# Banded scores on halves of the array, cross-attention values on column quarters, outputs turned back

### What does this kernel compute?

```
# banded: 32 heads, window 8
s = (q @ k^T) * scale, weighted by the local mask;  p = softmax(s);  y = p @ v;  x += y @ proj_w + proj_b
# cross: 16 heads
q = qdq(x) @ qdq(wq) + bq;  k, v = split(ctx @ wkv + bkv)
p = softmax(q @ k^T / sqrt(32));  o = p @ v;  x += qdq(o) @ qdq(wp) + bp
```

### Which lines change?

In the banded stage a pair of groups (2j and 2j+1) is scored together: for each block, the first group's heads use rows 0 to 63 of the array and the second's rows 64 to 127, each into its own bank. In the cross stage the values (32 columns of one head) become the stationary side and the probabilities of a head (256 queries) the moving side; four heads write four quarters of the output's partitions. A strip of zeros with one column of ones, shifted by j, is the stationary side of further matmuls that gather the sums of the probabilities in one bank. ScalarE copies the outputs and the sums to SBUF, TensorE transposes them back, and VectorE normalises a whole tile of 128 queries at once.

```diff
-            def scores(i, g):                       # pe_banded
-                j, half = divmod(g, 2)
-                if not (isinstance(i, int) and i == 0 and g < 2):
-                    pe.wait_ge(st.scores_done, i * 8 + (g - 1))
-                o = ps[:, g % 2, 0:NBLK * WIDE]
-                pe.matmul(o, ident_b, outside, start=True, stop=False)
-                for b in range(NBLK):
-                    last = pe.matmul(o[:, b * WIDE:(b + 1) * WIDE],
-                                     QBD[:, g * NBLK + b, :, :].rearrange("p h q -> p (h q)"),
-                                     bKT[:, j, BLK * b:BLK * b + WIDE], start=False, stop=b == NBLK - 1)
-                last.then_inc(st.scores_full, 1)
+            def scores(i, j):
+                if not (isinstance(i, int) and i == 0 and j == 0):
+                    pe.wait_ge(st.scores_done, i * 8 + 2 * j)
+                for half in range(2):
+                    pe.matmul(ps[:, half, 0:NBLK * WIDE], ident_b, outside, start=True, stop=False)
+                for b in range(NBLK):
+                    for half in range(2):
+                        r = slice(64 * half, 64 * half + 64)
+                        last = pe.matmul(ps[:, half, b * WIDE:(b + 1) * WIDE],
+                                         QBD[r, (2 * j + half) * NBLK + b, :, :].rearrange("p h q -> p (h q)"),
+                                         bKT[r, j, BLK * b:BLK * b + WIDE], start=False, stop=b == NBLK - 1)
+                        if b == NBLK - 1:
+                            last.then_inc(st.scores_full, 1)
...
-                    if now:
-                        scores(i, u)
+                    if now and u % 2 == 0:
+                        scores(i, u // 2)
...
-            def values(i, par, u):                  # pe_cross
-                t, j = divmod(u, KT_D)
-                if t == 0:
-                    pe.wait_ge(st.probs_ready, i * 8 + (2 * j - 6))
-                first = i == 1
-                if u % 2 == 0 and not (first and t == 0):
-                    pe.wait_ge(st.pv_done, i * 4 - 5 + u // 2)
-                for h in range(4):
-                    c = (4 * (j % 2) + h) * (DH0 + 1)
-                    for k in range(TT):
-                        last = pe.matmul(ps[:, 6 + j // 2, c:c + DH0 + 1], cPT[:, k, 4 * j + h, t * P:(t + 1) * P],
-                                         cV[par][k][:, 4 * j + h, :], start=(k == 0), stop=(k == TT - 1))
+            def values(i, par, j):
+                pe.wait_ge(st.probs_ready, i * 8 + (2 * j - 6))
+                if j == 0 and i > 1:
+                    pe.wait_ge(st.pv_done, 2 * (i - 1))
+                if j == 0 and i > 3:
+                    pe.wait_ge(r["logits_ready"], i - 3)
+                if j == 2:
+                    pe.wait_ge(st.out_kept, 2 * i - 1)
+                rows = [slice(DH0 * h, DH0 * (h + 1)) for h in range(4)]
+                for k in range(TT):
+                    for h in range(4):
+                        last = pe.matmul(ps[rows[h], 6, (j % 2) * T:(j % 2 + 1) * T], cV[par][k][:, 4 * j + h, 0:DH0],
+                                         cPT[:, k, 4 * j + h, :], start=(k == 0), stop=(k == TT - 1))
+                for k in range(TT):
+                    for h in range(4):
+                        last = pe.matmul(ps[rows[h], 7, 0:T], strip[:, DH0 - 1 - j:2 * DH0 - 1 - j], cPT[:, k, 4 * j + h, :],
+                                         start=(j == 0 and k == 0), stop=(j == KT_D - 1 and k == TT - 1))
                 if j % 2 == 1:
                     last.then_inc(st.pv_full, 1)
+
+            def turn_back(i, t):
+                if t == 0:
+                    pe.wait_ge(st.out_kept, 2 * i)
+                    for n in range(TT):
+                        pe.transpose(ps[:, 7, n * P:(n + 1) * P], SUMS[:, n * P:(n + 1) * P], ident)
+                else:
+                    pe.wait_ge(st.pv_done, 2 * i - 1)
+                for j in range(KT_D):
+                    last = pe.transpose(ps[:, 6, j * P:(j + 1) * P], OF[:, j, t * P:(t + 1) * P], ident)
+                last.then_inc(st.out_full, 1)
...
-                    if behind:                      # step of pe_cross, u = 2 to 5
+                    if behind and u < 4:
                         values(i, before, u)
+                    elif behind:
+                        turn_back(i, u - 4)
...
-                if behind:                          # after top(i)
-                    values(i, before, 6)
...
-                    values(i, before, 7)            # ahead of turn_out(i, 0)
...
+            def keep_out(i, half):                  # act_cross
+                act.wait_ge(st.pv_full, 2 * i - 1 + half)
+                last = act.copy(OF[:, 2 * half:2 * half + 2, :], ps[:, 6, :].rearrange("p (j q) -> p j q", j=2))
+                if half == 1:
+                    last = act.copy(SUMS, ps[:, 7, 0:T])
+                last.then_inc(st.out_kept, 1)
...
-            def normalise(i, t, half):              # dve_cross
-                dve.wait_ge(st.pv_full, i * 4 - 3 + (2 * t + half))
-                o = ps[:, 6 + half, 0:8 * (DH0 + 1)].rearrange("p (h d) -> p h d", h=8)
-                ch.done(dve.reciprocal(crinv, o[:, :, DH0]))
-                ch.done(dve.tensor_tensor(cOn[t][:, half * D // 2:(half + 1) * D // 2].rearrange("p (h d) -> p h d", h=8), o[:, :, 0:DH0],
-                                          crinv.rearrange("p (h o) -> p h o", o=1).to_broadcast([P, 8, DH0]), ALU.mult))
+            def normalise(i, t):
+                dve.wait_ge(st.out_full, 2 * i - 1 + t)
+                if t == 0:
+                    ch.done(dve.reciprocal(crinv.rearrange("p t j h -> p t h j"),
+                                           ps[:, 7, 0:T].rearrange("p (t h x) -> p t h x", t=TT, h=4)[:, :, :, 0:KT_D]))
+                heads = crinv[:, t, :, :].rearrange("p j (h o) -> p (j h) o", o=1)
+                ch.done(dve.tensor_tensor(cOn[t].rearrange("p (h d) -> p h d", h=NH0), ps[:, 6, :].rearrange("p (h d) -> p h d", h=NH0),
+                                          heads.to_broadcast([P, NH0, DH0]), ALU.mult))
                 dve.sem_inc(st.pv_done, 1)
```

More of the change, by code:

```diff
@@ L306, in __init__ @@
         self.pv_done = sem("cross_pv_done")
+        self.out_kept = sem("cross_out_kept")
+        self.out_full = sem("cross_out_full")
         self.on_ready = sem("cross_on_ready")
@@ L460, in decoder @@
         cV[1][1] = area(scr, 14080, NH0, DH0 + 1)
+        OF, SUMS = cPT[:, 0, 0:KT_D, :], cPT[:, 0, KT_D, :]
+        strip = sb("sum_strip", [P, 2 * DH0])
         QF = area(W, 17968, T)
@@ L491, in decoder @@
         negtop = small[:, 208:240].rearrange("p (t h) -> p t h", t=TT)
-        crinv = small[:, 240:248]
+        crinv = small[:, 32:64].rearrange("p (t j h) -> p t j h", t=TT, h=4)
         bmax = small[:, 22:30]
@@ L1557, in step @@
                         if behind:
-                            pe.wait_ge(st.pv_done, i * 4 - 2)
+                            pe.wait_ge(st.pv_done, 2 * i - 1)
                         route_logits(i, 0)
@@ L1670, in step @@
                     key_high(i, 0)
+                if st.has(i, "values"):
+                    keep_out(i, 0)
                 if late:
@@ L1674, in step @@
                     query_high(i, 1)
+                if st.has(i, "values"):
+                    keep_out(i, 1)
+                if ahead:
                     key_high(i, 1)
@@ L1813, in step @@
                     query(i, 0)
-                if behind:
-                    normalise(i, 0, 0)
                 if ahead:
@@ L1824, in step @@
                         query(i, 1 + u // 5)
-                    if behind and u == 3:
-                        normalise(i, 0, 1)
+                    if behind and u in (4, 6):
+                        normalise(i, u // 6)
                     if ahead and u in (3, 7):
@@ L1831, in step @@
                 if behind:
-                    normalise(i, 1, 0)
                     quantise_out(i, 0)
@@ L1836, in step @@
                     key_low(i, 3)
-                if behind:
-                    dve.wait_ge(st.pv_full, i * 4)
                 if routed:
                     take_logits(i - 3)
-                if behind:
-                    normalise(i, 1, 1)
                 if after:
@@ L1908, in pool_cross @@
             ch.fresh()
[L1909 to L1912, removed]
+            ch.done(pool.memset(strip[:, :], 0.0))
+            ch.done(pool.memset(strip[:, DH0 - 1:DH0], 1.0))
             for k in range(2):
```

### What does the profiler show before the change?

The page is one execution under the profiler, slowest core; times in us unless marked ns, Lnnn a source line. Parts: engine busy times, 40 slices in busy tenths (PEclk is TensorE's granted clock), DMA queues, the critical chain, the costliest instruction groups (busy, mean ns, idle before and its releaser), DMA issues.

```text
span 2377.3 us, 37309 instructions
## 1 busy us (share of the span) xinstructions
PE 2061.2 (87%) x12393; PEld 1598.3 (67%) x12408; DVE 1730.5 (73%) x2715; ACT 1182.3 (50%) x2150; POOL 686.5 (29%) x892
## 2 busy tenths in 40 slices
PE   6999998834799999999489999941999999999997
PEld 4666555512368778777377888930788888888885
DVE  4687888887836666656367776531899999999996
ACT  2444444423543333333233434331788888888884
POOL 1022222125410011000321221105255555545553
PEclk9999999866999999999799999755999999999998
DMA  5000000007000000000443333065033143143110
GB/s 228 1 2 9 9 9 9 11 17 270 10 14 14 13 13 13 13 14 13 76 99 85 77 86 81 2 272 172 23 145 145 44 153 138 40 157 137 39 49 5
DMA packets 85467, 160.70 MB, mean 68 GB/s; under 512 B 39482, under 2 KB 64314, under 8 KB 81152
## 3 DMA queue, kind: packets, MB, share of 16 engines
q1 hardware_dynamic: 68448, 113.75, 15.6%
q0 software_dynamic: 11312, 35.55, 4.2%
q10 hardware_dynamic: 5616, 10.23, 1.5%
HBM read 98.51 MB, written 33.18 MB: 55 GB/s over the span
## 4 chain that ended last, share of the span: by engine, by line
PE 71%; DVE 13%; POOL 4%; issue 4%; ACT 4%; DMA 1%; SPq 1%; DVEq 0%; ACTq 0%; POOLq 0%; PEldq 0%; another core or an unknown queue 0%
PE ps L689 22%; PE ps L2410 9%; PE ps L2412 9%; PE ps L2411 9%; PE ps L1122 5%; PE ps L1433 4%; PE ps L1144 2%; PE ps L2405 1%; PE ps L1417 1%; POOL sorted_rows L2294 1%; PE ps L1133 1%; PE ps L1445 1%; PE ps L695 1%; DVE small L543 1%; ACT W L1232 1%
## 5 line engine op out<-in xcount | busy, mean ns | idle before, releaser
L2524 DVE TENSOR_TENSOR ring<-W,ring 128x1024 fp32r<-128x1024 f32 x390 | 469.4, 1250 | 31.8 <-ACT ring_last L2484 22.1
L2484 ACT CAST ring<-W 128x1024 fp32r x390 | 397.5, 1052 | 124.7 <-PE ps L2412 114.6
L689 PE MATMUL ps<-scr,W 128*128 128x256 f32 (+1 forms) x1408 | 336.9, 384 | 12.0 <-DVEq L1773 2.6
L689 PEld LDWEIGHTS ps<-scr,W 128*128 128x128 f32 (+1 forms) x1408 | 248.6, 186 | 53.4 <-issue 9.6
L689 PE MATMUL ps<-W,scr 128*128 128x512 f32 x512 | 245.9, 625 | 11.1 <-DVEq L830 4.4
L2410 PE MATMUL ps<-ring,rows_turned 128*128 128x512 f32 x546 | 217.0, 398 | 6.4 <-DVE ring L2524 6.4
L2412 PE MATMUL ps<-ring,rows_turned 128*128 128x512 f32 x546 | 214.5, 393 | 0.0
L2411 PE MATMUL ps<-ring,rows_turned 128*128 128x512 f32 x546 | 214.3, 392 | 0.0
L2568 POOL TENSOR_SCALAR scr<-scr,cst 128x512 f32<-128x512 f32 x38 | 142.6, 3752 | 197.5 <-ACT scr L2467 195.0
L689 PEld LDWEIGHTS ps<-W,scr 128*128 128x128 f32 x512 | 96.5, 199 | 119.3 <-issue 108.5
L556 POOL TENSOR_TENSOR small<-small 128x2 f32<-128x2 f32 x120 | 30.7, 256 | 474.5 <-DVE small L549 468.1
(11 more groups left out here) (306 smaller groups left out, 4427.1 us busy)
## 6 DMA issues: line engine op xcount, KB each, us to landing
W<-in_w SPq DMA_DIRECT2D x16, 2048.0 KB, 12.3
W<-in_wo SPq DMA_DIRECT2D x8, 2048.0 KB, 17.4
sorted_rows<-scr POOLq DMA_DIRECT2D x1, 10062.0 KB, 44.3
rowb<-sorted_rows ACTq DMA_DIRECT2D x39, 256.0 KB, 2.7
query_rows<-q_high SPq DMA_DIRECT2D x64, 128.0 KB, 3.0
key_rows<-k_high SPq DMA_DIRECT2D x64, 128.0 KB, 3.2
W<-in_w_qkv SPq DMA_DIRECT2D x2, 3072.0 KB, 11.6
W<-in_ctx_t SPq DMA_DIRECT2D x8, 512.0 KB, 3.7
```

What stands on the lines that cost most here:

```text
L689: last = pe.matmul(o, w(k), x(k), start=(k == 0), stop=(k == KT_D - 1))
L2484: act.copy(ring[slot][:, 0, :], chunk_of_weights(off[c >= UPS], c)).then_inc(ex["chunk_high"], 1)
L2524: dve.tensor_tensor(ring[slot][:, 1, :], chunk_of_weights(off[c >= UPS], c), ring[slot][:, 0, :].bitcast(F32), ALU.subtract).then_inc(ex[" ...
```

### What were the times without the change?

| what | value |
|---|---|
| time, median of 3 | 2378.87 us (2378.33 to 2386.05) |
| profiled execution, its time | 2379.13 us |
| profiled execution, its span | 2377.3 us |
| busy over the span | PE 87%, PEld 67%, DVE 73%, ACT 50%, POOL 29% |
| chain that ended last, by engine | PE 71%, DVE 13%, POOL 4%, issue 4%, ACT 4% |
| chain, by line | banded scores (L1122) 5%, cross values (L1433) 4% |
| one banded step, 816.70 to 873.90 us | PE 55.80 us busy, DVE 35.33, ACT 22.12, granted clock 1.00 |
| cross stage, 1250 to 1310 us | PE 58.04 us busy, DVE 45.25, ACT 23.90, granted clock 0.97 |

### What was expected?

TensorE was taken to set the pace in the banded stage, busy 55.80 of 57.20 us per step. Minus 40 us there and minus 5 us in the cross stage gave 2334 us, range 2306 to 2362.

### What happened to the run time?

Faster: a run takes 1.6% less time than it did.

| | before | after |
|---|---|---|
| time, median of 4 runs each | 2382.46 us (2378.33 to 2389.57) | 2345.24 us (2341.97 to 2346.25) |
| ratio to before, 95% interval | | 0.9838 (0.9809 to 0.9868) |
| profiled execution, span | 2377.3 us | 2344.4 us |
| banded stage, first mask matmul to first scaling matmul of the cross stage | 468.7 us | 442.5 us |
| cross stage, from there to the first matmul of the routing plan | 440.8 us | 434.5 us |

The change is faster by 1.6%: 38.6 us by the ratio, 37.2 us by the medians. In the profiled executions the span is 32.9 us shorter: 26.2 us in the banded stage and 6.3 us in the cross stage. TensorE's busy time, however, fell by 43.9 and 36.2 us. So in this pair of traces the first stage kept 60% of what TensorE saved, the second 17%.

The account below looks back on a forecast made before the run.

Parts of the forecast that it names:

- A banded pass costs its weight load, and halves overlap.: Banded scores: 118 ns passes, bound by loading 128 stationary columns, fall to 65 to 75 ns on alternating halves; about 46 us saved.
- Writing both score banks at once gives back 6 us.: Banded stage: writing both score banks at once may cost 6 us of the saving, leaving minus 40 us.
- Column quarters overlap over 256 columns.: Cross stage values: 32 passes over 256 columns on column quarters take about 2.0 us a group, four groups 8 us.
- the strongest way to a slower kernel: Cross quarters do not overlap (3.4 us a group, about 6 us more per step), half-height loads queue: 2425 us; slower 0.06.
- In the cross stage, TensorE's part is a wash and about 1 us per step is won behind it, 5 us in all.: Cross stage: TensorE's 10.3 us on the chain become 10.4 us; VectorE loses one normalisation, about 1 us per step; minus 5 us.
- the tail of the last batch: End of the cross stage: a longer tail, with three ScalarE copies per batch, gives back some of the gain; no separate size.

### Why was the prediction right in its time, and where its steps missed?

The prediction said 2334 us, within 2306 to 2362, and faster; measured were 2345.24 us against 2382.46 us, a ratio of 0.9838 (0.9809 to 0.9868). The main cause of the gain is that the banded scores alternate between the lower and the upper 64 rows of the array, so that the weight loads of two halves overlap: 32 passes took 1.92 us instead of 3.44 us. With the same passes in an order that does not alternate, 32 took 3.29 us and the kernel was slower than before (ratio 1.0157, 1.0137 to 1.0177). Alternating the rows also alternates the PSUM bank that is written; no run takes the two apart, but passes on column quarters that write one bank overlapped too (16 passes over 256 columns in 0.86 to 1.00 us). With the banded part alone the kernel took 0.9876 (0.9851 to 0.9901) of the time before. That the time came out within 11 us of the forecast is in part luck, as two errors worked against each other: the banded stage gave back some 16 us more than forecast, and the cross stage gained more than the traced pair shows, by a path that the prediction had counted as a loss.

Step by step:

- **A banded pass costs its weight load, and halves overlap.** Right. A pass took 107.5 ns with 48 moving columns, and the cross values' passes with 33 columns took as long (1.71 us for 16). In halves without alternation a pass took 103 ns, with it 60 ns; 65 to 75 ns had been forecast. The saving on the scores is 48.6 us (47.5 ns times 1024), forecast 46 us. The forecast came so close because its 118 ns for a pass before, read from busy time, was about 10 ns too high, and its 65 to 75 ns for the new pass were too high by about as much. The Trainium skill's page "TensorE: Matmul & The Clock Gate", section "LDWEIGHTS (loading the stationary operand)", says that a load's time goes by its columns and not its rows, 1/1.2 ns for each; by that an estimate for 128 columns is 107 ns at any height. The trace agrees: passes on the same rows start 112 ns apart on 128 rows and 111 to 113 ns apart on 64 rows, where alternated ones start in twos 6 to 8 ns apart.
- **Writing both score banks at once gives back 6 us.** This step failed, in its size and in its cause: TensorE's wait for VectorE's mask was 0.6 us, and about half of the loss came from ScalarE's copies of the queries, which the prediction did not name. The banded stage became 26.2 us shorter (468.7 to 442.5 us; other traces of the same code had up to 447.0 us), so 22 us were given back. Idle time of TensorE rose by 17.6 us (35.3 to 53.0 us). Of that, 11.7 us are waits for these copies of the queries into the stationary matrix, eight copies and 2.9 us for each block. Each second group of scores, 1.88 us with its mask matmul, had stood between two projections of queries that share a bank; the change moved it into the slot ahead of them, and the copies came to light. With half of these copies left out, the stage became 18.3 us shorter in the new kernel but 10.1 us in the old. About 2 us more went to the matmuls right behind each pair: eight passes there took 1.92 us instead of 1.80 us, 0.12 us times 32, while eight passes that no longer stand behind a group took 1.74 us instead of 1.80 us. Of the remaining 9 us some 6 us are other waits of TensorE; they were not taken apart. The Trainium skill's "TensorEngine Tiling (Array Packing)", section "Key Properties", says that a change of the tiling mode drains TensorE, while different tiles load and multiply in parallel. The rows agree, with twos of loads 6 to 8 ns apart and the 0.12 us behind each pair, though no run took the 0.12 us apart.
- **Column quarters overlap over 256 columns.** Right: 16 passes took 0.86 to 1.00 us, a group of values and sums 1.86 us where 2.0 us had been forecast. So the strongest way to a slower kernel, quarters that queue one behind another, did not come.
- **In the cross stage, TensorE's part is a wash and about 1 us per step is won behind it, 5 us in all.** This step failed, though the stage won 6.3 us in the two profiled executions. TensorE's part was no wash: four groups of 1.86 us per step stand where eight of 1.71 us stood, and its busy time fell by 36.2 us. In the steady steps nothing of that arrived: one such step took 47.4 us instead of 45.3 us. VectorE's eight maxima of 1.23 us with two normalisations of a whole tile between them now set the pace; TensorE waits for them, and after such waits its clock was at the lower level for a projection (3.57 us instead of 1.73 us). With maxima over half of the keys the step fell to 44.3 us and the stage by 18.7 us; with most of ScalarE's new copies taken away the stage stayed at 435.5 us. The gain came in the tail of the last batch, which the prediction had counted as a loss: 149.1 us before, 132.1 us after. There TensorE did little but values, often at 1.2 GHz, where a group of the old ones took 3.25 to 3.45 us. The granted clock over the tail was 0.74 before and 0.81 after; how much of the tail's gain is clock and how much fewer passes was not taken apart.

So the terms, in us: scores -46 forecast, -48.6 measured; given back in the banded stage +6 and +22; cross stage -5 and -6.3. The sum, -45 forecast, was -32.9 in the profiled spans. The timed gain is 38.6 us. The old tail explains at least a part of that difference: in three profiled executions with the old cross stage it took 149.1, 163.5 and 163.6 us, and the one of the kernel before was the shortest of them, with the highest granted clock (0.74, against 0.66 in the two others). With the new values it took 132.1, 132.1 and 134.3 us. By the means of these traces the cross stage won 12.6 us (448.3 to 435.7 us) and not 6.3 us; the timed gain of the whole change over that of the banded part alone, 38.6 and 29.6 us, is 9.0 us.

### What carries over to other kernels?

Here a matmul with 33 or 48 moving columns cost its weight load (107.5 ns), and a half-height load was not cheaper; the gain came only when consecutive passes used different rows (60 ns), so look at the order of the passes, not at their size. When an engine at 98% busy gets faster, look for the next engine's work that its old order had hidden: here moving each second group of scores into the slot before it laid copies of 2.9 us open. A saving on an engine in one stage is worth most where it has no other work, as in the tail here, and in steady steps it is worth what the other engines leave of it. And one pair of traces is a thin base for a gain of a few us: the same code of the cross stage took 440.8 to 452.2 us.

### What did the runs show of the hardware that had not been expected?

- Work that was cheaper for TensorE made it slower elsewhere: after waits of 0.31, 0.66 and 1.21 us ahead of one projection, the granted clock was 0.66 in the mean of the 5 us from 1356 us, and its eight passes took 3.57 us instead of 1.73 us. With maxima over half of the keys the granted clock over the last four steady steps was 0.99 instead of 0.94.
- The same 1024 half-height passes, not alternated, went with a granted clock of 0.91 over the banded stage, the alternated ones with 0.98, and the stage took 28 us more than the length of the passes explains.
- In the tail with the old values, in the kernel with the banded part alone, TensorE was busy 14.3 to 14.8 of each 15 us from 1475 to 1520 us and had a granted clock of 0.50; with the new values it was busy 12.1 of 15 us from 1505 to 1520 us at 1.00.
- A projection of eight full-height passes took 0.12 us longer behind half-height passes than behind full-height ones (1.92 against 1.80 us).
